# Experts of even images read in place by register, and a weight split moved to another stage

## What was changed

Of each pair of images, the first (even) image's expert is no longer copied: TensorE loads the expert's number into a register of its own and reads `w1a` and `w2a` at that address. The odd image's expert is still copied, so `w1s` and `w2s` are half as large, and VectorE and ScalarE make 8 copies each where they made 16. The space that this leaves holds `fw1_hi` and `fw2_hi`, so that GpSimd's split of `fw1` and `fw2` can stand in its program ahead of the wait for the first feed-forward's end: it waits for the first block's attention and for the weights. The zeroing of `vx`, `xp_hi` and `xp_lo` follows it. The transfer of the last stage's weights, whose buffers share the space of `w1a` and `w2a`, now waits for the last matmuls of the first feed-forward, and no longer for the last copies.

```diff
@@ -241,14 +241,14 @@
             prob = sb("prob", [128, 2, HEADS, SLOT], where=reg)
             pT = sb("pT", [128, 2, HEADS // 2, 2, SEQ], where=reg)
         with ExitStack() as reg:
-            w1s = sb("w1s", [128, 2, 2, CH, FFN], where=reg)
-            w2s = sb("w2s", [128, 2, 2, FC, EMB], where=reg)
+            w1s = sb("w1s", [128, 2, CH, FFN], where=reg)
+            w2s = sb("w2s", [128, 2, FC, EMB], where=reg)
+            fw1_hi = sb("fw1_hi", [128, CH, DFF], F32R, where=reg)
+            fw2_hi = sb("fw2_hi", [128, DC, EMB], F32R, where=reg)
         with ExitStack() as reg:
             vx = sb("vx", [128, 2, CH, 128 + CHH], where=reg)
             kvm = sb("kvm", [128, 2, 2, CH, 128 + CHH], where=reg)
             xp_hi = sb("xp_hi", [128, CH, IMGS * SLOT], F32R, where=reg)
-            fw1_hi = sb("fw1_hi", [128, CH, DFF], F32R, where=reg)
-            fw2_hi = sb("fw2_hi", [128, DC, EMB], F32R, where=reg)
         with ExitStack() as reg:
             gate = sb("gate", [128, ROUTE, TOK], where=reg)
         holdB = sb("holdB", [128, 8192])
@@ -390,8 +390,8 @@
             sp.dma_start(fw1[:, :, :], ffn_w1).then_inc(S["fw_in"], 16)
             sp.dma_start(fw2[:, :, :], ffn_w2).then_inc(S["fw_in"], 16)
 
-            sp.wait_ge(S["w1_copied"], IMGS)
-            sp.wait_ge(S["w2_copied"], IMGS)
+            sp.wait_ge(S["f1_mm"], PAIRS)
+            sp.wait_ge(S["f2_mm"], PAIRS)
             for e in range(BLOCKS):
                 if e == SHARED + 2:
 
@@ -479,16 +479,9 @@
             pool.tensor_tensor(kv_lo, qkv[:, :, EMB:], kv_hi[:, :, :].bitcast(F32), ALU.subtract)\
                 .then_inc(S["kv_lo"], 1)
 
-            pool.wait_ge(S["f1_mm"], PAIRS)
-            pool.wait_ge(S["f2_mm"], PAIRS)
-            pool.memset(vx[:, :, :, 128:], 1.0).then_inc(S["pool_setup"], 1)
-            pool.memset(xp_hi[:, :, :].bitcast(F32), 0.0).then_inc(S["pool_setup"], 1)
-
-            pool.memset(xp_lo[:, :, :].bitcast(F32), 0.0).then_inc(S["pool_setup"], 1)
-
+            pool.wait_ge(S["pv_mm"], PAIRS)
             pool.wait_ge(S["fw_in"], 32)
 
-            pool.wait_ge(S["slotted"], HALVES)
             n = 0
             for raw, upper, lower in ((fw1, fw1_hi, fw1_lo), (fw2, fw2_hi, fw2_lo)):
                 for k in range(CH):
@@ -500,6 +493,13 @@
                     pool.tensor_tensor(lower[:, part, :], raw[:, part, :], upper[:, part, :].bitcast(F32),
                                        ALU.subtract).then_inc(S["fw_lo"], 1)
 
+            pool.wait_ge(S["f1_mm"], PAIRS)
+            pool.wait_ge(S["f2_mm"], PAIRS)
+            pool.memset(vx[:, :, :, 128:], 1.0).then_inc(S["pool_setup"], 1)
+            pool.memset(xp_hi[:, :, :].bitcast(F32), 0.0).then_inc(S["pool_setup"], 1)
+
+            pool.memset(xp_lo[:, :, :].bitcast(F32), 0.0).then_inc(S["pool_setup"], 1)
+
             for n, (lo, hi, raw) in enumerate(weight_parts(0) + weight_parts(1)):
 
                 pool.wait_ge(S["w_hi"], n + 1)
@@ -645,11 +645,9 @@
                 if p >= 2:
 
                     act.wait_ge(S["f2_mm"], p - 1)
-                for i in range(2):
-                    r = (2 * p + i) % 8
-                    e = act.value_load(pick[r:r + 1, p // HPAIRS, 0:1], min_val=0, max_val=EXP - 1)
-                    act.activation(w2s[:, p % 2, i, :, :], w2a[:, bass.ds(e, 1), :, :], ACT.Copy)\
-                       .then_inc(S["w2_copied"], 1)
+                r = (2 * p + 1) % 8
+                e = act.value_load(pick[r:r + 1, p // HPAIRS, 0:1], min_val=0, max_val=EXP - 1)
+                act.activation(w2s[:, p % 2, :, :], w2a[:, bass.ds(e, 1), :, :], ACT.Copy).then_inc(S["w2_copied"], 1)
 
 
             act.wait_ge(S["w2a_in"], 16)
@@ -980,10 +978,9 @@
                 if p >= 2:
 
                     dve.wait_ge(S["f1_mm"], p - 1)
-                for i in range(2):
-                    r = (2 * p + i) % 8
-                    e = dve.value_load(pick[r:r + 1, p // HPAIRS, 0:1], min_val=0, max_val=EXP - 1)
-                    dve.tensor_copy(w1s[:, p % 2, i, :, :], w1a[:, bass.ds(e, 1), :, :]).then_inc(S["w1_copied"], 1)
+                r = (2 * p + 1) % 8
+                e = dve.value_load(pick[r:r + 1, p // HPAIRS, 0:1], min_val=0, max_val=EXP - 1)
+                dve.tensor_copy(w1s[:, p % 2, :, :], w1a[:, bass.ds(e, 1), :, :]).then_inc(S["w1_copied"], 1)
 
             first_matrix(0)
             centre(1, 1, h)
@@ -1497,9 +1494,24 @@
             turn_hot(0)
             pe.wait_ge(S["bias_ready"], 1)
 
+            first_expert = {}
+
+            def load_expert(p):
+
+                pe.wait_ge(S["pick_ready"], p // HPAIRS + 1)
+                r = 2 * p % 8
+                first_expert[p] = pe.value_load(pick[r:r + 1, p // HPAIRS, 0:1], min_val=0, max_val=EXP - 1)
+
+            def up_weights(p, i, k):
+
+                return w1s[:, p % 2, k, :] if i else w1a[:, bass.ds(first_expert[p], 1), k, :]
+
+            def down_weights(p, i, k):
+                return w2s[:, p % 2, k, :] if i else w2a[:, bass.ds(first_expert[p], 1), k, :]
+
             def rows_up(p):
 
-                pe.wait_ge(S["w1_copied"], 2 * p + 2)
+                pe.wait_ge(S["w1_copied"], p + 1)
                 if p >= 2:
 
                     pe.wait_ge(S["f1_gelu"], p - 1)
@@ -1509,7 +1521,7 @@
                 for k in range(CH):
                     for i in range(2):
                         pe.matmul(ps[64 * i:64 * i + 64, p % 2, :], xn[:, k, slot(2 * p + i)],
-                                  w1s[:, p % 2, i, k, :], start=(k == 0), stop=False)
+                                  up_weights(p, i, k), start=(k == 0), stop=False)
                 pe.wait_ge(S["hot_columns"], p // HPAIRS + 1)
                 for i in range(2):
                     last = pe.matmul(ps[64 * i:64 * i + 64, p % 2, :], hotT[:, 2 * p + i, :], bias_parts[:, 0:FFN],
@@ -1528,7 +1540,7 @@
 
             def rows_down(p):
                 pe.wait_ge(S["f1_T_ready"], p + 1)
-                pe.wait_ge(S["w2_copied"], 2 * p + 2)
+                pe.wait_ge(S["w2_copied"], p + 1)
                 if p >= 1:
 
                     pe.wait_ge(S["f2_ready"], p)
@@ -1538,7 +1550,7 @@
                 for k in range(FC):
                     for i in range(2):
                         last = pe.matmul(ps[64 * i:64 * i + 64, 4, 0:EMB], hgT[:, p % 2, k, 64 * i:64 * i + 64],
-                                         w2s[:, p % 2, i, k, :], start=False, stop=(k == FC - 1))
+                                         down_weights(p, i, k), start=False, stop=(k == FC - 1))
                 last.then_inc(S["f2_mm"], 1)
 
             def turn_out(p):
@@ -1562,6 +1574,7 @@
 
             for p in range(PAIRS + 3):
                 if p < PAIRS:
+                    load_expert(p)
                     rows_up(p)
                 if 1 <= p <= PAIRS:
                     turn_rows(p - 1)
```

## The program it belongs to

```python
def _L0_ffn_ref(hidden_states, Wp1, bp1, Wp2, bp2, W1, b1, W2, b2, Wo, bo):
    last = hidden_states[:, -1, :]
    logits = gelu(last @ Wp1 + bp1) @ Wp2 + bp2
    sel = jnp.argmax(softmax(logits, axis=-1), axis=-1)      # one expert per image
    w1 = W1[sel]                                             # [16, 256, 512]
    w2 = W2[sel]                                             # [16, 512, 256]
    h = gelu(einsum('bsh,bhf->bsf', hidden_states, w1) + b1[sel][:, None, :])
    reasoned = einsum('bsf,bfh->bsh', h, w2) + b2[sel][:, None, :]
    return hidden_states + 0.3 * (reasoned @ Wo + bo)

# the whole:
h = tokens(x)
h = h + attention(layernorm(h))
h = h + _L0_ffn_ref(layernorm(h))
h = h + _L1_attn_ref(layernorm(h))     # linear attention, then gelu(LN(x) @ w1 + b1) @ w2 + b2 with w1 [256, 1024]
h = h + _L1_ffn_ref(layernorm(h))      # two of eight experts per token, and a shared one
```

## Baseline

| | before |
|---|---|
| median of 3 runs | 388.34 us |
| range of the runs | 388.09 to 390.36 us |
| profiled execution, its own time | 386.9 us |
| its span in the trace | 385.3 us |
| mean granted clock of TensorE in it | 0.964 |
| PE busy | 339.3 us (88%) |
| DVE busy | 229.6 us (60%) |
| ACT busy | 178.1 us (46%) |
| POOL busy | 129.1 us (34%) |

### Profiler output for the unedited kernel

How to read it: one execution, slowest core, us unless ns; L and a number is a source line. 1 busy time by engine, 2 the same in 40 slices (tenths; PEclk the granted TensorE clock), 3 DMA queues, 4 the chain that set the end, 5 groups by cost and what they waited for, 6 DMA issues and landing times.

```text
span 385.3 us, 7001 instructions
## 1 busy us (share of the span) xinstructions
PE 339.3 (88%) x2654; PEld 278.1 (72%) x2654; DVE 229.6 (60%) x482; ACT 178.1 (46%) x351; POOL 129.1 (34%) x130
## 2 busy tenths in 40 slices
PE   5969798588999767689799997799899999999996
PEld 4859466234446454457599985799799999999996
DVE  2559696744732389998678525725844635645541
ACT  4357444449556241332463745734343533633530
POOL 5495365500000308943000014333242532523540
PEclk9999899679999999768999999999999999999999
DMA  8994006200001400031100000064303213020001
GB/s 267 435 435 194 1 4 247 111 0 2 1 2 44 183 0 1 0 115 51 63 0 2 1 3 0 0 219 175 112 3 112 76 39 114 15 99 3 0 2 61
DMA packets 9394, 30.72 MB, mean 80 GB/s; under 512 B 1385, under 2 KB 3281, under 8 KB 8850
## 3 DMA queue, kind: packets, MB, share of 16 engines
q1 hardware_dynamic: 9058, 30.07, 21.1%
q0 software_dynamic: 304, 0.22, 0.2%
HBM read 29.67 MB, written 0.61 MB: 79 GB/s over the span
## 4 chain that ended last, share of the span: by engine, by line
PE 61%; DVE 17%; ACT 8%; issue 8%; POOL 2%; DMA 1%; DVEq 1%; ACTq 0%; SPq 0%; POOLq 0%
PE ps L1346 12%; PE ps L1348 11%; PE ps L1347 11%; PE ps L1540 3%; PE ps L1326 3%; PE ps L1511 3%; PE ps L1340 3%; DVE hlo L1276 2%; PE ps L1332 2%; DVE kx L887 2%; PE ps L1430 2%; PE ps L1419 2%; DVE prod L1305 1%; POOL sil L524 1%; DVE hg L1091 1%
## 5 line engine op out<-in xcount | busy, mean ns | idle before, releaser
L1346 PE MATMUL ps<-xhi,guhi 128*128 128x288 f32 (+1 forms) x240 | 72.2, 301 | 3.8 <-DVE prod L1305 3.6
L1347 PE MATMUL ps<-xhi,gulo 128*128 128x288 f32 (+1 forms) x240 | 70.7, 295 | 0.0
L1348 PE MATMUL ps<-xlo,guhi 128*128 128x288 f32 (+1 forms) x240 | 70.6, 294 | 0.0
L524 POOL TENSOR_TENSOR sil<-sil,gate 128x288 f32<-128x288 f32 (+1 forms) x48 | 44.9, 936 | 69.6 <-ACT sil L789 67.7
L1305 DVE TENSOR_TENSOR prod<-sil,ps 128x288 f32<-128x288 f32 (+1 forms) x60 | 26.9, 450 | 64.9 <-POOL sil L524 51.4
L789 ACT ACTIVATE sil<-ps 128x288 f32<-128x288 f32 (+1 forms) x60 | 24.4, 407 | 65.4 <-PE ps L1348 65.4
L1346 PEld LDWEIGHTS ps<-xhi,guhi 128*128 128x128 f32 (+1 forms) x240 | 42.9, 179 | 7.3 <-DVE prod L1305 5.2
L1347 PEld LDWEIGHTS ps<-xhi,gulo 128*128 128x128 f32 (+1 forms) x240 | 42.9, 179 | 0.1
L1348 PEld LDWEIGHTS ps<-xlo,guhi 128*128 128x128 f32 (+1 forms) x240 | 42.9, 179 | 0.0
L1346 PE MATMUL ps<-hhi,dnhi 128*128 128x288 f32 (+1 forms) x120 | 35.9, 299 | 1.9 <-DVE hlo L1276 1.9
L1348 PE MATMUL ps<-hlo,dnhi 128*128 128x288 f32 (+1 forms) x120 | 35.4, 295 | 0.0
(11 more groups left out here) (235 smaller groups left out, 781.0 us busy)
## 6 DMA issues: line engine op xcount, KB each, us to landing
guraw<-moe_gu SPq DMA_DIRECT2D x10, 704.0 KB, 4.1
w1a<-w1x SPq DMA_DIRECT2D x1, 4096.0 KB, 15.9
w2a<-w2x SPq DMA_DIRECT2D x1, 4096.0 KB, 26.0
gate<-gate_dram SPq DMA_DIRECT2D x9, 288.0 KB, 6.4
dnraw<-moe_down SPq DMA_DIRECT2D x10, 256.0 KB, 4.2
fw<-ffn_w SPq DMA_DIRECT2D x2, 1024.0 KB, 10.2
X<-patches SPq DMA_DIRECT2D x6, 288.0 KB, 4.6
dnraw<-moe_down SPq DMA_DIRECT2D x10, 96.0 KB, 4.5
```

What stands on the lines that cost most here:

```text
L524: pool.tensor_tensor(sil[0:rows, 1, n % 2, :], sil[0:rows, 0, n % 2, :], gate[0:rows, e - SHARED, half(t)], ALU.mult).then_inc(S["gated"], 1)
L1346: pe.matmul(bank, whi, xh, start=first, stop=False)
L1347: pe.matmul(bank, wlo, xh, start=False, stop=False)
L1348: return pe.matmul(bank, whi, xl, start=False, stop=final)
```

## Forecast, written ahead of the run

The prediction took VectorE, slowed by GpSimd, to bound the kernel in the linear attention. Its terms summed as 388.3 - 6.6 - 2 - 2 + 1 + 1.6 = 380.3 us, range 375 to 386.

## On the chip

Faster: a run takes 1.4% less time than it did.

| | before | after |
|---|---|---|
| median | 388.42 us (4 runs) | 383.76 us (4 runs) |
| range of the runs | 388.09 to 390.36 us | 381.94 to 384.60 us |
| profiled execution, its own time | 386.9 us | 384.22 us |
| its span | 385.3 us | 382.6 us |
| mean granted clock | 0.964 | 0.963 |

The ratio of after to before is 0.9864, with a 95% interval of 0.9814 to 0.9913: 1.4% faster, 4.7 us by the medians.

A forecast was written before the change was run, and what follows sets the result against it.

The forecast's parts named there:

- four passes of the split at 1.66 us of held time each: Linear attention: moving the weight split's four passes out saves 4 x 1.66 = 6.6 us, all on the path.
- The step that failed is the clock: Linear attention: with less waiting for VectorE, part of TensorE's clock drop should go; 2 us gained, with doubt.
- the 2 us for ScalarE's copies: First feed-forward: ScalarE's copies halve, and two pairs' copies lie in the chain near 90 us; up to 2 us gained.
- The charge of 1.6 us for TensorE's register reads: First feed-forward: TensorE reads a register for each pair, mostly hidden behind queued work; 0.2 us x 8 = 1.6 us lost.
- the way to a slower kernel: TensorE's sequencer hides nothing: loads 4.6 us, address work at 48 matmuls 8 us; 394 us. Slower by over 1%: chance 0.05.
- The charge of 1 us for the moved split: First feed-forward, about 76 to 91 us: the moved split can hold VectorE's w1s copies once or twice; 1 us net lost.
- 8.6 us credited for held instructions and clock: Linear attention: 6.6 us for VectorE instructions no longer held by the weight split, plus 2 us for TensorE's clock.

## Looking back

### Why the time fell by 4.7 us, where 8.1 us were forecast

**Main cause.** The kernel got faster because GpSimd's split of the second feed-forward's weights left the linear attention, where VectorE set the pace and was held by it, for 6.6 us in all. With the split put back, and the experts still read in place, the kernel took 388.22 us, against 383.49 us with it moved and 388.71 us for the kernel before in the same series. By the ratios the kernel with the split put back took 0.4% less than the kernel before (from 0.8% less to 0.1% more), the changed kernel 1.3% less (0.8 to 1.8%). So the moved split is most of the gain, 3.5 us by the ratios and 4.7 us by the medians. With idle stretches of TensorE filled in both, so that its clock stays up for longer, the two placements differ by 6.3 us (388.11 against 381.77).

**The 6.6 us of held VectorE instructions were there, and are gone.** The prediction took four passes of the split at 1.66 us of held time each. The traces show it directly: a minimum between SBUF buffers took 2.07 us beside a GpSimd subtraction of 2.39 us, and 0.28 us free, and ended when the subtraction ended; all such extra time beside this split adds up to 6.6 us before and is gone after. Instructions that read PSUM, such as the sum of keys and bias (0.41 us), were the same beside GpSimd and free. The Trainium skill, SBUF — State Buffer, section Who interferes with whom, says that VectorE and GpSimd share a pair of SBUF ports as an exclusive lock, taken for a whole instruction by whichever issues first, and that VectorE wants it for copies and scalar operations in modes that use both pairs of ports, and for operations with two SBUF inputs beside a GpSimd operation that reads SBUF. The traces agree in all the pairs of instructions looked at: 2.07 us beside 2.39 us is one.

That all of the 6.6 us lay on the path, as the prediction had it, no trace of the changed kernel shows: the stage became 2.6 and 5.2 us shorter. Held time does reach the end of the stage nearly whole where little else changes. With the first experts' subtractions taken out too, 4.8 us of held time went and the stage fell by 4.5 us (32.1 to 27.6), with the clock at one half for over 10 us in both.

**The step that failed is the clock: 2 us were credited on top of the 6.6, and no trace of the changed kernel has them.** The prediction held that TensorE, waiting less, would keep its clock for longer, and read this from 160 to 170 us of the kernel before, where VectorE was busy 9.79 of 10 us. These 10 us lie behind the weight split; what stretched VectorE's work in them were the first experts' subtractions (2.82 us for 0.76, 1.54 for 0.65), which the change leaves.

In the first trace of the changed kernel the stretch from the second half's queries to the output projection shrank by 2.6 us only (34.7 to 32.1). TensorE's clock fell to one half at 143 us, behind an idle stretch of 3.16 us, and for 10 us TensorE was the one to wait for: the queries took 4.21 us for 2.21. The kernel before had the very same idle stretch and kept its full clock there; its falls lay at 160 and 170 us, where part of them hid behind held VectorE work. The idle stretch is made by a chain of VectorE and ScalarE ahead of the queries, and the change leaves it. Nor does the fall behind it come with the moved split: with the split put back it was there (queries 4.21 us), and with ScalarE's copies doubled in the changed kernel it was not (2.21 us), and the stage took 28.7 us, 6.0 less than before. In a second trace of the unaltered changed kernel the fall lasted 3.5 us and the stretch took 29.5 us, 5.2 us less than before (0.6 us of it was given back by another fall just behind it, at 173 us); filled with extra matmuls, the clock stayed full there and it took 28.1 us.

Whether less waiting shortens the time at half clock stays open. From 138 to 180 us of the traces it was about 14 us in the first traces of both kernels, 7 in the second trace of the changed one and 20 with the split put back. With the extra matmuls it was 10 us with the split in the stage and 3 without, and there the stage fell by 5.9 us (34.0 to 28.1) for 3.2 us less of held VectorE time, which speaks for some such gain.

The Trainium skill, TensorE: Matmul & The Clock Gate, section What's actually happening, says that the window in which TensorE's activity is watched runs free and does not start with the kernel, so that the same kernel shows a varying number of slow matmuls from run to run. That agrees with the two traces of one program: the fall behind the same idle stretch lasted 10 us in one and 3.5 in the other. The run times spread over 7 us in this series (380.4 to 387.6), and the slowest run had the lowest mean clock, 0.955; what the phase was, no run here shows.

**The first feed-forward gave less than the 2 us for ScalarE's copies, and this stays partly open.** The trace of the kernel with only the reading in place shows that stage 1.9 us shorter, from 42.9 to 41.0 us, as the first trace of the changed kernel does; a wait of TensorE for ScalarE of 0.97 us is gone in both. In a second trace of the changed kernel the stage took 43.3 us, 1.5 us of it by a longer stretch at half clock. The time of the kernel with only the reading in place, 388.22 against 388.71 us, is 0.5 us less, with an interval from 3.3 us faster to 0.3 us slower. With ScalarE's copies doubled again TensorE's waits for ScalarE came back in the trace, 0.27 and 1.11 us, but the time did not move beyond its noise (382.94 us). Ahead of this stage identical code ended between 75.5 and 79.0 us in the traces, with the clock at one half at differing places, so a microsecond here is below what these runs can tell.

**The charge of 1.6 us for TensorE's register reads was too high: 0.4 us at the first pair, nothing at the steady ones.** The prediction took 0.2 us for each of eight pairs. A steady pair took 5.26 us before and after, without a gap between its matmuls. At the first pair nothing ran on TensorE that could hide the load, and the first matmul came 0.52 us behind the copy it waits for, instead of 0.14; in a trace where that copy came late it was 0.13 again. That address work at each of the 48 matmuls could cost 8 us, which was the way to a slower kernel, no trace shows.

**The charge of 1 us for the moved split was of the right size, and varies.** It stood for copies of experts that GpSimd's split holds at its new place, in the first feed-forward. In one trace of the changed kernel a copy of an expert took 2.77 us instead of 0.69 beside it and TensorE waited 0.78 us; in the other the two copies took 1.52 and 2.08 us and TensorE did not wait for them. That stage is TensorE's own work for most of its length, so VectorE has time to be held.

**What it adds up to.** Of 8.6 us credited for held instructions and clock, the linear attention gave 2.6 us in one trace and 5.2 us in the other, and the first feed-forward between 1.9 us and nothing. The measured 4.7 us lies between. The predicted time, 380.3 us, was 3.5 us low. It would have been lower still but for luck: the charge for the register reads was 1.2 us too high and made up for part of the clock's credit.

**Moving such work is no gain in itself.** When GpSimd's subtractions for the first experts were also taken out of the linear attention and put beside the second feed-forward, that stretch became the shortest of all (27.6 us), but the kernel took 387.61 us: there VectorE's subtractions on the way to TensorE were held for 3.30 and 5.19 us instead of 0.46, and TensorE waited up to 4.7 us for one. The holds are read from one trace.

### What to carry to other kernels

When GpSimd runs beside a stage that VectorE bounds, compare each VectorE instruction's duration with its free one in the same trace: the sum of the differences is about what moving GpSimd's work can give, and it must be charged again at the new place, where it is cheap only if TensorE's own work leaves VectorE time. A stage freed in this way soon meets the next bound, here TensorE at half clock behind an idle stretch that the change does not touch, so do not credit a restored clock while that idle stretch stays. Where such falls wander from run to run, one trace can show less than half of a gain; a second trace of the same kernel is the cheapest check.

### What the runs showed that was not expected

- The same kernel's stretch of 30 us took 32.1 us in one trace and 29.5 us in another. VectorE was held for 4.8 and 5.1 us in it, so what differed was the half clock, 10 and 3.5 us long behind the same idle stretch of 3.16 us. The kernel before kept its full clock behind that idle stretch.
- A VectorE subtraction, free at 0.46 us, took 5.19 us while GpSimd ran its instructions one behind the other, the longest of them 3.14 us: it was held for longer than any one GpSimd instruction lasts.
- Eight register reads and 48 matmuls with addresses from a register cost TensorE 0.4 us in all: 0.4 us at the first pair, and 5.26 us a steady pair with and without them.
